# One block for attention and projection: the projection's weight and residual loads are issued inside the attention loop

**Profile.** One profiled execution on the slowest core, in us unless ns is written; L12 is line 12 of the kernel. 1 busy time (PEld: TensorE's weight loads), 2 busy tenths in 40 slices (PEclk: granted clock), 3 DMA queues, 4 the chain that ended last, 5 costly groups with the idle time before them and its releaser, 6 DMA issues. The chain is left out here.

```text
span 977.6 us, 11068 instructions; the slowest of 8 cores (962.0 to 977.6 us)
## 1 busy us (share of the span) xinstructions
PE 698.9 (71%) x3584; PEld 339.3 (35%) x3584; DVE 574.4 (59%) x943; ACT 336.0 (34%) x395; POOL 110.0 (11%) x92
## 2 busy tenths in 40 slices
PE   1158999999999999755553137973777545988890
PEld 1123444444444444344442003530233222444340
DVE  2353354545454534355553027996398896899996
ACT  3365343434343434456664002220021243243220
POOL 1001111111111111000000020001000000112313
PEclk9997999999999999955555557995698877989995
DMA  9444889999999997100001995239621310111122
GB/s 169 130 160 43 83 110 141 161 143 154 147 153 150 152 95 68 20 1 0 2 1 57 241 234 148 95 108 179 101 87 44 87 43 1 44 44 44 43 87 86
DMA packets 116840, 94.20 MB, mean 96 GB/s; under 512 B 101168, under 2 KB 101296, under 8 KB 113584
## 3 DMA queue, kind: packets, MB, share of 16 engines
q0 software_dynamic: 103680, 33.56, 35.5%
q1 hardware_dynamic: 13104, 59.94, 17.9%
HBM read 118.65 MB, written 8.39 MB: 130 GB/s over the span
## 5 line engine op out<-in xcount | busy, mean ns | idle before, releaser
L286 PE MATMUL pF<-aT,wqb 128*128 128x512 bf16 x736 | 279.1, 379 | 1.2 <-DMA wqb<-wqkvT 1.1
L288 PE MATMUL pF<-aT,wqb 128*128 128x512 bf16 x736 | 279.0, 379 | 0.0
L484 PE MATMUL pF<-wpb,sT 128*128 128x512 bf16 x256 | 109.6, 428 | 76.5 <-DMA wpb<-wpT 75.3
L520 PE MATMUL pF<-qk,xqs 128*128 128x512 bf16 x512 | 116.9, 391 | 3.7 <-ACT xqs L815 3.7
L487 PE MATMUL pF<-wpb,sT 128*128 128x512 bf16 x256 | 110.3, 431 | 0.0
L286 PEld LDWEIGHTS pF<-aT,wqb 128*128 128x128 bf16 x736 | 71.9, 98 | 89.3 <-issue 2.7
L288 PEld LDWEIGHTS pF<-aT,wqb 128*128 128x128 bf16 x736 | 72.0, 98 | 86.4
L301 POOL DMA_DIRECT2D wqb<-wqkvT x48 | 55.0, 1146 | 333.6 <-PE pF L288 243.5
L113 DVE CAST qT<-pF 128x512 bf16<-128x512 f32 x16 | 42.4, 2649 | 65.0 <-PE pF L288 50.4
L113 DVE CAST vT<-pF 128x512 bf16<-128x512 f32 x16 | 42.9, 2678 | 59.6 <-PE pF L288 59.6
L520 PEld LDWEIGHTS pF<-qk,xqs 128*128 128x128 bf16 x512 | 51.1, 101 | 66.2 <-issue 10.5
(11 more groups left out here) (104 smaller groups left out, 865.2 us busy)
## 6 DMA issues: line engine op xcount, KB each, us to landing
wqb<-wqkvT POOLq DMA_DIRECT2D x48, 512.0 KB, 10.6
ktc<-wkT SPq DMA_DIRECT2D x32, 512.0 KB, 8.8
ktb<-wkT SPq DMA_DIRECT2D x32, 512.0 KB, 3.8
xbuf<-x_att SPq DMA_DIRECT2D x8, 1024.0 KB, 6.6
xr<-x_res SPq DMA_DIRECT2D x8, 1024.0 KB, 10.9
wpb<-wpT POOLq DMA_DIRECT2D x32, 256.0 KB, 11.0
out<-xr SPq DMA_DIRECT2D x8, 1024.0 KB, 3.8
bias_b<-bias SPq DMA_DIRECT2D x1, 1024.0 KB, 4.8
```

What stands on the lines that cost most here:

```text
L286: tn.matmul(pa[:, :], wch, aT[:, 1024 * c:1024 * c + 512], start=st, stop=sp)
L288: mm = tn.matmul(pb[:, :], wch, aT[:, 1024 * c + 512:1024 * c + 1024], start=st, stop=sp)
L484: tn.matmul(pF[2 * (idx % 2)][:, :], lhs, wpb[:, 1024 * m:1024 * m + 512], start=st, stop=sp)
L520: mm = tn.matmul(pF[u][:, :], xqs[Mt % 2][:, 128 * c:128 * (c + 1)], qk[:, 2048 * c + 512 * u:2048 * c + 512 * (u + 1)], start=(c == 0), s ...
```

**Timings so far.**

- time, median of 3 executions: 980.12 us (975.76 to 1044.7)
- profiled execution: 979.16 us, span of its slowest core 977.6 us
- spans of the 8 cores: 962.0 to 977.6 us, granted clock 0.836 to 0.843
- PE / DVE / ACT / POOL busy: 71% / 59% / 34% / 11% of the span
- HBM read / written: 118.65 MB / 8.39 MB

**Computes.**

```python
def reference(x, w_qkv, w_proj, kernel, bias):          # x: (1, 8192, 2048) f32
    # attention over the 16 heads of each token, on layernorm(x)
    qkv = (layernorm(x) @ w_qkv.T).reshape(B, N, 3, 16, 128)
    q, k, v = qkv[:, :, 0], qkv[:, :, 1], qkv[:, :, 2]
    att = softmax(einsum('bnid,bnjd->bnij', q, k) * 128 ** -0.5)
    out = einsum('bnij,bnjd->bnid', att, v).transpose(0, 2, 1, 3).reshape(B, N, 2048)
    x = x + out @ w_proj.T
    # 8-bit fake-quantized dense layer on layernorm(x), relu, quantized again
    y = relu(fq(layernorm(x), -1) @ fq(kernel, 0) + fq(bias, -1))
    return x + fq(y, -1)
```

**Patch.** The third block's own opening is removed, so its instructions follow those of attention on each engine without a barrier in between. What the barrier ordered is ordered by new waits: GpSimd loads slab m of wpb when the slab of vT under it has been transposed (cV8t at 2m+2), SyncE loads xr tiles 2 to 7 at once and tiles 0 and 1 after attention's last copy (cO8e at 32), and TensorE begins the projection after that copy. The counts of the xr waits follow the new order of the tiles.

```diff
-    if PHASES >= 4:
-     with nc.Block() as blk:
         @blk.gpsimd
         def _(g):
             for m in range(NC):
+                g.wait_ge(S_("cV8t"), 2 * m + 2)
                 if m >= 4:
                     g.wait_ge(S_(f"dWp{m % 4}"), 16 * (m // 4))
                 src = d_wpT[128 * m:128 * (m + 1), 0:1024]
...
         @blk.sync
         def _(sync):
-            for t in range(NT):
-                if t >= 2:
-                    sync.wait_ge(S_(f"dXr{t % 2}"), 16 * (t // 2))
+            _xq = {2: 0, 3: 0, 4: 1, 5: 1, 6: 2, 7: 2, 0: 3, 1: 3}
+            for t in (2, 3, 4, 5, 6, 7, 0, 1):
+                if t < 2:
+                    sync.wait_ge(S_("cO8e"), NG)
+                if _xq[t] >= 1:
+                    sync.wait_ge(S_(f"dXr{t % 2}"), 16 * _xq[t])
                 inc(sync.dma_start(xr[:, 2048 * t:2048 * (t + 1)],
                                    d_xres[128 * t:128 * (t + 1), :]),
                     f"dXr{t % 2}", 16)
...
+            tn.wait_ge(S_("cO8e"), NG)
             for h in range(2):
                 for Mt in range(NT):
...
             v.wait_ge(S_("dMM"), idx + 1)
-            v.wait_ge(S_(f"dXr{Mt % 2}"), 16 * (Mt // 2 + 1))
+            _xpos = {2: 1, 4: 2, 6: 3, 0: 4, 3: 1, 5: 2, 7: 3, 1: 4}[Mt]
+            v.wait_ge(S_(f"dXr{Mt % 2}"), 16 * _xpos)
```

**Effect.** New time over old: 0.9588, so faster.

The changed kernel takes 937.61 us (median), the kernel before 977.44 us in the same comparison: ratio 0.9588, 95% interval 0.9574 to 0.9603, about 40 us less. The predicted 940 us and its range 930 to 952 hold. In a few executions cores ran at a lower granted clock (up to 1008.69 us for the changed kernel, 1044.7 us for the kernel before); these count in the medians and not in the ratio. The profiled execution took 935.01 us, its slowest core (core 6) 933.4 us, against 979.16 and 977.6 us (core 2).

What follows compares the result with a forecast made beforehand. The prediction took DMA to bound the stretch between attention and projection. Moving sixteen wpb and six xr loads into attention brings the first xr add from 598.65 to near 559; 980 less 40 is 940 us, range 930 to 952.

Steps and rivals of the forecast that it cites:

- VectorE's first ktb moves from 579.76 to about 544: Behind attention: VectorE gets its first piece of dense weight near 544 instead of 579.76, where it had 52.47 us without work.
- 2.5 MB of loads stay behind attention: After attention's last copy: xr 0 and 1, then ktb; up to the first ktb 2.5 MB, 11 us at 229 GB/s.
- 2 us for the last weight slabs: Behind attention, ahead of VectorE's first ktb: the last wpb slabs add 2 us to the 11 us of loads.
- The first xr add comes near 559: First projection tile folded into xr: four ktb pieces at 3.13 us, 2 us of waits; 559 against 598.65, 40 us.
- TensorE does not hold it up: Start of the projection: 32 matmuls at 0.59 us each from 530 end by 549, even at the low clock.
- The stall for the second half of the weight stays: Later in the projection: the second half of wpb still waits for tile 8, so the rest only shifts.
- Attention's rounds grow little: Attention loop: a chain of short waits, VectorE and ScalarE about half busy; loads inside it cost up to 8 us.
- the way to a slower kernel: Attention loop: loads and their issue stretch each 3.6 us round by 1.5 us, 50 us in all, 990 us; slower 0.02.

**Why the prediction was right.**

The main cause of the 40 us: with the loads of the projection weight (wpb) and of the residual (xr) inside attention, the first add of a projection tile to xr came 26.2 us after attention's last copy instead of 68.8 us, and everything behind it moved up by about as much. These are the slowest cores; over all eight the distance was 64.7 to 68.8 us before and 24.0 to 26.9 us after. Five kernels that differ only in when and in which order loads are issued, and the kernel before, show it; the first column is the distance from attention's last copy to the first xr add in the profiled execution.

| kernel | copy to first xr add, us | time, us | ratio to before |
|---|---|---|---|
| before | 68.8 | 977.44 | 1 |
| changed | 26.2 | 937.61 | 0.9588 |
| changed, xr behind attention | 47.4 | 958.4 | 0.9811 |
| changed, wpb behind attention | 50.7 | 962.3 | 0.9860 |
| changed, both behind attention | 67.0 | 978.9 | 1.0014 |
| changed, two ktb pieces early too | 18.8 | 930.84 | 0.9524 |

A ktb piece is a part of the dense weight that VectorE quantizes; four of them come ahead of the first xr add. The last four rows are from a comparison in which the kernel before took 976.45 us.

Where the distance differs by d from the changed kernel's, the time differs by nearly d: +21.2 and +20.8, +24.5 and +24.7, +40.8 and +41.3, -7.4 and -6.8 us, and for the kernel before +42.6 and +39.8 us.

Point by point, what the prediction said:

- *VectorE's first ktb moves from 579.76 to about 544, since 2.5 MB of loads stay behind attention, 11 us at 229 GB/s and 2 us for the last weight slabs.* Measured 543.32. The mechanism was right; that the sum came so close is partly luck, since its terms were off in opposite ways. The slabs cost nothing: the last one was issued at 524.68 and had landed 4.0 us later, ahead of the loads of xr tiles 0 and 1 at 531.36. Those loads began to move near 533.6, a start of 2.2 us that the sum did not name. By 543.2 both xr tiles and two ktb pieces had moved, not one: 3.15 MB instead of 2.5. And they moved at 328 GB/s (533.6 to 543.2), not at 229. The Trainium skill (DMA: Bandwidth & Descriptors, Specifications) puts the HBM limit of one core at about 358 GB/s; by that the 3.15 MB would take 8.8 us of moving alone, an estimate from that page. The trace is near it on the whole, with 9.6 us, but not throughout: from 537.0 to 541.3 the rate was 376 GB/s, above that figure, and the measurement decides.
- *The first xr add comes near 559, 40 us earlier.* Measured 556.84, 41.8 us earlier; four ktb pieces and their waits took 13.5 us, 14.5 were forecast. With two ktb pieces taken out of the queue behind attention it came 7.5 us earlier still, which confirms that this queue set it. The forecast of 940 us took 40 us from 980.12, the median of three executions; from the 977.44 us measured with the result the same 40 us would give 937.4.
- *TensorE does not hold it up: its first 32 matmuls end by 549 even at the low clock.* They ended at 541.3, so the forecast held with room. The 0.59 us that the forecast gave each is the length of one that stands alone; one behind another they started every 0.43 us at a granted clock of 0.50 (1.2 GHz), and from about 537, after gapless matmuls since 531.85, every 0.22 us at 0.99 (2.4 GHz). TensorE then waited for the first quantized ktb.
- *The stall for the second half of the weight stays.* It did: 101.4 us from the first to the ninth xr add against 102.7 before.
- *Attention's rounds grow little, with up to 8 us allowed; the way to a slower kernel was 1.5 us a round.* They grew by nothing. From the first copy to the last it is 111.30 us in both traces. Where DMA was 0.91 busy at 262 GB/s (420 to 440), a round took 3.59 to 3.60 us (copies at 426.43, 430.02 and 433.62), as before (425.68, 429.28 and 432.87).

The removed barrier has no share that can be measured: without it, and with all loads behind attention, the ratio to the kernel before is 1.0014 (0.9992 to 1.0036). What its removal did is to let the loads be issued earlier.

The two groups of loads don't add up like costs on one engine. Weights early alone saved 18 us, residual early alone 14 us, both together 40 us. The first xr add needs both, the finished tile (TensorE, waiting for wpb) and VectorE free of its first quantizing pieces (waiting for ktb behind xr), so the later of two chains sets it. They are tied, too: with the weights alone put back, VectorE's fourth ktb piece waited 14.47 us for a transpose that TensorE does behind the first tile. When both groups are late they also share the DMA engines and stretch each other: eight xr tiles took 25.3 us in the queue with wpb out of the way, and 34 to 35 us with it.

**What to carry to other kernels.**

The barrier between two stages cost nothing measurable by itself here, and 40 us by the loads that it held back: look for a stretch where the DMA share is 0.00 ahead of one where it is near 1, and move loads across as soon as the memory under them is dead, slab by slab if lifetimes allow. Follow every chain to the instruction that needs them all before deciding which load to move; moving only the one with the longest wait in the list gives less than half here. After the move read the first wait again: what queues ahead of the next needed load (here two residual tiles ahead of ktb) is the next few microseconds.

**What the runs showed of the hardware.**

DMA traffic, 0.91 busy at 262 GB/s from 420 to 440, and its issue from GpSimd cost a loop of short dependent instructions nothing: 111.30 us from attention's first copy to its last, with and without. The groups of VectorE's lines between 418 and 530 us, the kernel before first, the changed kernel second (line, operation, count, busy us, mean ns, idle before):

```profile
L395 DVE TENSOR_SCALAR Abuf<-Embuf,cols 128x128 bf16<-128x128 bf16 x124 | 23.0, 250 | 3.6 <-DVE cols L390 0.3
...
L383 DVE TENSOR_TENSOR Embuf<-Ebuf,mask 128x512 bf16<-128x512 bf16 x30 | 12.8, 426 | 37.8 <-ACT Ebuf L357 37.8
```

```profile
L395 DVE TENSOR_SCALAR Abuf<-Embuf,cols 128x128 bf16<-128x128 bf16 x124 | 23.0, 250 | 3.6 <-DVE cols L390 0.3
...
L383 DVE TENSOR_TENSOR Embuf<-Ebuf,mask 128x512 bf16<-128x512 bf16 x30 | 12.8, 425 | 37.9 <-ACT Ebuf L357 37.9
```

The multiplication with two on-chip inputs takes 425 ns against 426. The Trainium skill (GPSIMD Engine Reference, Key points) says that GpSimd shares its SBUF interfaces with VectorE, with contention for instructions of two inputs. No run here shows whether an issue of a load contends so: by the records none of the sixteen issues (0.53 us each, one in every second round) overlaps a multiplication; the last ends at 525.21, ahead of one at 525.45.

The loads that convert f32 to bf16 cost the DMA engines about what their reading costs, and not what their writing does. The queues of the kernel before between 420 and 720 us, where q0 carries wpb alone and q1 xr and ktb (packets, MB, share of the engines' time):

```profile
q1 hardware_dynamic: 4608, 20.97, 22.0%
q0 software_dynamic: 4608, 8.39, 20.0%
```

By MB as listed wpb costs 2.38% against 1.05%, 2.3 times as much; the 8.39 MB are the bf16 bytes, and by the 16.8 MB read it is 1.19%. Where one kind of load moves alone it comes out alike, in us of all sixteen engines per MB: ktb 3.1 (before, 605 to 660), xr 3.0 (xr put back, 533 to 559), wpb 6.7 by what is written and 3.4 by what is read (changed, 441 to 525). It is no price per packet either: xr moves 8 KB a packet and ktb 4 KB. So by what it reads, the first half of wpb is as large as all of xr, 8.4 MB each. Holding either back cost 25 and 21 us; that the equal size is the reason is not shown, since the first ends with TensorE's last slab and the second with VectorE's queue.
